# Attention of a fused transformer kernel, written in another order on all engines

### Which function is being tuned?

```python
# h: (32, 114, 256)
h = h + attn(layernorm(h))
h = h + ffn(layernorm(h))

def attn(x):                       # per sequence, one head
    qk = silu(x @ wqk + bqk)       # 128 wide
    q, k = qk * gamma[0] + beta[0], qk * gamma[1] + beta[1]
    v = silu(x @ wv + bv)          # 256 wide
    sim = einsum('bid,bjd->bij', q, k) / S + rel_pos_bias
    a = where(causal, 0.5 * (1 + erf((sim - mu) / (std * sqrt(2)))), 0)
    return einsum('bij,bjd->bid', a, v)

def ffn(x):                        # 8 experts, top 2
    logits = x @ w_router.T
    top_vals, top_idx = top_k(logits, 2)
    rw = softmax(top_vals)
    ...                            # the two experts' SiLU-gated layers, weighted by rw
```

### Which lines change?

All four engines' `attn_step` are rewritten, with steps counted from 0 instead of 2. On TensorE, `scores(g)` now stand in front of `attended(g - 1)` in a step, where before `attended` of the preceding group stood in front of `values` and `scores` of the next; the second half of the values stands behind `attended` and `turn_rows`. On VectorE, `invert` and `weigh` of a group close the step. On TensorE a group g was turned in step g + 2, had its scores in g + 3, `attended` in g + 4 and all of its routing in g + 5; now it is turned in step g - 1, has its scores in g, `attended` in g + 1, `turn_routed` and `router` in g + 2 and `ranks` in g + 3. On ScalarE the load of the Silu table moves from ahead of `query_key_silu` to right behind the Gelu. GpSimd sends 5 and then 3 rows' sets of one group in a step instead of 2 of one and 6 of the next. No arithmetic changes.

```diff
-        LAST_LAG = 5
+        LAST_LAG = 3
+        SENT_FIRST = 5
...
             def query_key_silu(g):
-                act.activation(warm[:, 1:2], minus_half[0:1, 0:1], ACT.Silu)
...
                 act.activation(a_w, a_arg, ACT.Gelu).then_inc(a_er, 1)
+                act.activation(warm[:, 1:2], minus_half[0:1, 0:1], ACT.Silu)
...
 # ScalarE
-            def attn_step(i):
-                if has(i - 2) and i > 2:
-                    rows_turned(i - 2, 0)
-                    rows_turned(i - 2, 1)
-                if has(i - 4):
-                    routed_turned(i - 4, 0)
-                    routed_turned(i - 4, 1)
-                if has(i - 3):
-                    score_gelu(i - 3)
-                if has(i - 2) and i > 2:
-                    query_key_silu(i - 2)
-                if has(i - 3):
-                    gate_values(i - 3, 1)
-                if has(i - 2):
-                    query(i - 2)
-                if has(i - 4):
-                    weight(i - 4)
-                if has(i - 2):
-                    key(i - 2)
-                    gate_values(i - 2, 0)
-                if has(i - 1) and i > 1:
-                    norm_rows(i - 1)
-                if has(i - 3):
-                    routed_norm(i - 3)
+            def attn_step(g):
+                if has(g) and g:
+                    query_key_silu(g)
+                if has(g - 2):
+                    routed_turned(g - 2, 0)
+                    routed_turned(g - 2, 1)
+                if has(g):
+                    query(g)
+                    key(g)
+                if has(g + 1):
+                    norm_rows(g + 1)
+                if has(g - 2):
+                    weight(g - 2)
+                if has(g):
+                    gate_values(g, 0)
+                    score_gelu(g)
+                if has(g + 1):
+                    rows_turned(g + 1, 0)
+                    rows_turned(g + 1, 1)
+                if has(g):
+                    gate_values(g, 1)
+                if has(g - 1):
+                    routed_norm(g - 1)
...
 # GpSimd
-            def attn_step(i):
-                if has(i - 5):
-                    send_rows(i - 5, 6, 8)
-                if has(i):
-                    norm_ahead(i)
-                if i == 2:
+            def attn_step(g):
+                if has(g - 3):
+                    send_rows(g - 3, 0, SENT_FIRST)
+                if has(g + 2):
+                    norm_ahead(g + 2)
+                if g == 0:
                     pool.memset(padbuf[:, :, :], 0.0).then_inc(pad_zero, 1)
-                if has(i - 4):
-                    send_rows(i - 4, 0, 6)
-                if has(i - 2):
-                    routed_scale(i - 2)
+                if has(g - 1):
+                    routed_scale(g - 1)
+                if has(g - 3):
+                    send_rows(g - 3, SENT_FIRST, 2 * GB)
...
 # TensorE
-            def attn_step(i):
-                if has(i - 5):
-                    turn_routed(i - 5, 0)
-                    turn_routed(i - 5, 1)
-                if has(i - 3) and i > 3:
-                    query_key(i - 3)
-                if has(i - 5):
-                    router(i - 5)
-                if has(i - 4):
-                    attended(i - 4, 0)
-                    attended(i - 4, 1)
-                if has(i - 3):
-                    values(i - 3, 0)
-                    scores(i - 3)
-                    values(i - 3, 1)
-                if has(i - 2) and i > 2:
-                    turn_rows(i - 2, 0)
-                if has(i - 5):
-                    ranks(i - 5)
-                if has(i - 2) and i > 2:
-                    turn_rows(i - 2, 1)
-                if has(i - 2):
-                    bias_scores(i - 2)
+            def attn_step(g):
+                if has(g) and g:
+                    query_key(g)
+                if has(g - 2):
+                    turn_routed(g - 2, 0)
+                    turn_routed(g - 2, 1)
+                if has(g - 3):
+                    ranks(g - 3)
+                if has(g):
+                    values(g, 0)
+                if has(g - 2):
+                    router(g - 2)
+                if has(g):
+                    scores(g)
+                if has(g - 1):
+                    attended(g - 1, 0)
+                    attended(g - 1, 1)
+                if has(g + 1):
+                    turn_rows(g + 1, 0)
+                    turn_rows(g + 1, 1)
+                if has(g):
+                    values(g, 1)
+                if has(g + 1):
+                    bias_scores(g + 1)
+
+            bias_scores(0)
...
 # VectorE
-            def attn_step(i):
-                if has(i - 4):
-                    count(i - 4)
-                if has(i - 3):
-                    routed_bias(i - 3)
-                if has(i - 2):
-                    scale_scores(i - 2)
-                if has(i):
-                    norm_ahead_stats(i)
-                if has(i - 4):
-                    place_rows(i - 4)
-                if has(i - 2):
-                    invert(i - 2)
-                if has(i):
-                    norm_bias(i)
-                if has(i - 2):
-                    weigh(i - 2)
-                if has(i - 3):
-                    choose(i - 3)
-                if has(i - 2):
-                    add_attended(i - 2, 0)
-                    add_attended(i - 2, 1)
-                    routed_stats(i - 2)
+            def attn_step(g):
+                if has(g - 3):
+                    place_rows(g - 3)
+                if has(g + 1) and g:
+                    norm_bias(g + 1)
+                if has(g + 2):
+                    norm_ahead_stats(g + 2)
+                if has(g - 2):
+                    choose(g - 2)
+                if has(g):
+                    scale_scores(g)
+                if has(g - 1):
+                    add_attended(g - 1, 0)
+                    add_attended(g - 1, 1)
+                    routed_stats(g - 1)
+                if has(g - 2):
+                    count(g - 2)
+                if has(g - 1):
+                    routed_bias(g - 1)
+                if has(g):
+                    invert(g)
+                    weigh(g)
```

More of the change, by code:

```diff
@@ L913, in _ @@
             text_iterations(text_step)
-            def attn_step(i):
-                if has(i - 2) and i > 2:
-                    rows_turned(i - 2, 0)
-                    rows_turned(i - 2, 1)
-                if has(i - 4):
-                    routed_turned(i - 4, 0)
-                    routed_turned(i - 4, 1)
-                if has(i - 3):
-                    score_gelu(i - 3)
-                if has(i - 2) and i > 2:
-                    query_key_silu(i - 2)
-                if has(i - 3):
-                    gate_values(i - 3, 1)
-                if has(i - 2):
-                    query(i - 2)
-                if has(i - 4):
-                    weight(i - 4)
-                if has(i - 2):
-                    key(i - 2)
-                    gate_values(i - 2, 0)
-                if has(i - 1) and i > 1:
-                    norm_rows(i - 1)
-                if has(i - 3):
-                    routed_norm(i - 3)
-            for i in range(2, GROUPS + LAST_LAG):
-                attn_step(i)
+            def attn_step(g):
[21 more added lines that the diff above has]
+                    routed_norm(g - 1)
+            for g in range(GROUPS + LAST_LAG):
+                attn_step(g)
             def turn(j, k):
@@ L1130, in _ @@
             pool.wait_ge(rows_kept, GROUPS)
-            def attn_step(i):
-                if has(i - 5):
-                    send_rows(i - 5, 6, 8)
-                if has(i):
-                    norm_ahead(i)
-                if i == 2:
-                    pool.memset(padbuf[:, :, :], 0.0).then_inc(pad_zero, 1)
-                if has(i - 4):
-                    send_rows(i - 4, 0, 6)
-                if has(i - 2):
-                    routed_scale(i - 2)
-            for i in range(2, GROUPS + LAST_LAG):
-                attn_step(i)
+            def attn_step(g):
[4 more added lines that the diff above has]
+                if g == 0:
+                    pool.memset(padbuf[:, :, :], 0.0).then_inc(pad_zero, 1)
+                if has(g - 1):
+                    routed_scale(g - 1)
+                if has(g - 3):
+                    send_rows(g - 3, SENT_FIRST, 2 * GB)
+            for g in range(GROUPS + LAST_LAG):
+                attn_step(g)
             def send(j, k):
```

### What does the profiler show before the change?

The page is one execution under the profiler, slowest core; times in us unless marked ns, Lnnn a source line. Parts: engine busy times, 40 slices in busy tenths (PEclk is TensorE's granted clock), DMA queues, the critical chain, the costliest instruction groups (busy, mean ns, idle before and its releaser), DMA issues.

```text
span 1160.9 us, 19799 instructions
## 1 busy us (share of the span) xinstructions
PE 1019.3 (88%) x5646; PEld 818.8 (71%) x5647; DVE 714.1 (62%) x1864; ACT 578.9 (50%) x1273; POOL 601.2 (52%) x662
## 2 busy tenths in 40 slices
PE   5888999999999999998898862999999999999920
PEld 3678999999999999997576641566666666666610
DVE  1666999999999998886666652233333333333337
ACT  1466777877787777664766740222222222222223
POOL 4533776677667767777356565133333333333346
PEclk8998999999999999998978865999999999999965
DMA  9460001000100000120475323122222222222263
GB/s 272 125 182 18 1 1 65 1 1 2 65 1 1 25 1 2 59 61 23 125 283 168 116 60 111 28 45 45 42 45 45 45 45 45 42 45 45 41 151 121
DMA packets 54733, 75.49 MB, mean 65 GB/s; under 512 B 9348, under 2 KB 46978, under 8 KB 52612
## 3 DMA queue, kind: packets, MB, share of 16 engines
q1 hardware_dynamic: 32680, 49.24, 13.5%
q0 software_dynamic: 16640, 18.53, 9.5%
q10 hardware_dynamic: 5340, 6.83, 2.1%
HBM read 45.38 MB, written 29.14 MB: 64 GB/s over the span
## 4 chain that ended last, share of the span: by engine, by line
PE 71%; DVE 7%; POOL 5%; DMA 5%; ACT 5%; issue 5%; SPq 2%; POOLq 0%; ACTq 0%; DVEq 0%
PE bank L1512 19%; PE bank L1224 15%; PE bank L1528 9%; PE bank L1289 7%; PE bank L1284 3%; PE bank L1520 2%; PE bank L1355 2%; PE bank L1367 2%; DMA xtok<-in_tok_emb,tokens_s 2%; PE bank L1272 2%; PE bank L1273 1%; SPq L515 1%; POOL xtok L1002 1%; PE bank L1503 1%; DVE arena_b L1684 1%
## 5 line engine op out<-in xcount | busy, mean ns | idle before, releaser
L1152 POOL DMA_INDIRECT yrows<-arena_b,dest_i x64 | 99.7, 1557 | 273.4 <-ACT arena_b L961 262.2
L1512 PE MATMUL bank<-arena_a,arena_b 128*128 x512 | 236.2, 604 | 0.8 <-ACT arena_b L949 0.6
L1684 DVE SCALAR_TENSOR_TENSOR arena_b<-bank,sml,arena_b 128x304 f32<-128x304 f32 (+2 forms) x384 | 195.3, 522 | 20.0 <-ACT arena_b L742 17.1
L1998 DVE TENSOR_TENSOR arena_b<-bank,arena_b 128x512 f32<-128x512 f32 x64 | 44.3, 692 | 203.0 <-PE bank L1512 203.0
L1512 PEld LDWEIGHTS bank<-arena_a,arena_b 128*128 128x128 f32 x512 | 93.2, 192 | 100.0 <-issue 99.8
L1224 PE MATMUL bank<-xt_hi,w_hi 128*128 128x308 f32 x512 | 159.6, 312 | 3.0 <-DVE arena_b L1684 1.7
L1224 PE MATMUL bank<-xt_hi,w_lo 128*128 128x308 f32 x512 | 156.9, 307 | 0.0
L1224 PE MATMUL bank<-xt_lo,w_hi 128*128 128x308 f32 x512 | 156.6, 306 | 0.0
L1034 POOL TENSOR_TENSOR y_lo<-arena_b,y_hi 128x308 fp32r<-128x308 f32 x128 | 108.9, 864 | 30.8 <-ACT y_hi L766 30.6
L1040 POOL TENSOR_TENSOR u_halves<-arena_b,u_halves 128x308 fp32r<-128x308 f32 x128 | 109.7, 864 | 28.9 <-ACT arena_b L754 28.8
L1528 PE MATMUL bank<-arena_a,arena_b 128*128 x512 | 121.6, 380 | 1.6 <-DVE arena_b L2014 0.9
(11 more groups left out here) (193 smaller groups left out, 2221.7 us busy)
## 6 DMA issues: line engine op xcount, KB each, us to landing
arena_b<-xrows SPq DMA_DIRECT2D x64, 129.5 KB, 2.1
arena_a<-in_w_gate SPq DMA_DIRECT2D x4, 1024.0 KB, 10.4
arena_a<-in_w_up SPq DMA_DIRECT2D x4, 1024.0 KB, 10.4
arena_a<-in_w_down SPq DMA_DIRECT2D x4, 1024.0 KB, 7.6
yrows<-arena_b SPq DMA_DIRECT2D x1, 3648.0 KB, 18.6
h_all<-seq SPq DMA_DIRECT2D x8, 448.0 KB
w_raw<-in_w_in SPq DMA_DIRECT2D x3, 1024.0 KB, 4.7
arena_a<-yrows SPq DMA_DIRECT2D x4, 448.0 KB
```

Source lines behind the costliest of these rows:

```text
L1152: pool.indirect_dma_start(yrows, bass.IndirectOffsetOnAxis(ap=dest_i[:, k:k + 1], axis=0), f_y[k], None, compute_op=ALU.add).then_inc(y_se ...
L1512: mm = pe.matmul(bank[q][:, :], x_gt[k][:, d, :], w[:, d, bass.ds(e * FFN, FFN)], start=(d == 0), stop=(d == DC - 1))
L1684: dve.scalar_tensor_tensor(acc[:, :, back_:TXT], x[:, :, 0:TXT - back_], conv_w(s // GROUPS, c, tap), acc[:, :, back_:TXT], ALU.mult, ALU. ...
L1998: dve.tensor_tensor(f_h, bank[1][:, :], f_sg, ALU.mult).then_inc(f_hh, 1)
```

### How long did it take before?

| | |
|---|---|
| time, median of 3 runs | 1163.66 us (1160.97 to 1164.1) |
| the profiled execution's own time | 1162.72 us |
| its span | 1160.9 us |
| mean granted TensorE clock | 0.929 |
| TensorE busy | 1019.3 us (88%) |
| VectorE busy | 714.1 us (62%) |
| ScalarE busy | 578.9 us (50%) |
| GpSimd busy | 601.2 us (52%) |
| chain of waits, by engine | PE 71%, DVE 7%, POOL 5%, DMA 5%, ACT 5%, issue 5% |

### Faster or slower?

New time over old: 0.9886, so faster.

The changed kernel takes 1149.0 us (median of 4 runs, 1146.21 to 1150.11); the kernel before took 1162.32 us beside it (4 runs, 1158.58 to 1164.1). The ratio is 0.9886, with a 95% interval from 0.9854 to 0.9918: 13.3 us or 1.1% faster.

The account below looks back on a forecast made before the run. Attention was taken as held by TensorE and one latency. Six steps gaining about 3 us each, some 5 us at the start, some 3 us given back in the drain: 1163.7 - 19 = 1145 us, range 1136 to 1156 us.

Parts of the forecast that it names:

- A gap of 2 us before `attended`, and a low clock behind it: Attention step: TensorE stands about 2 us before every `attended`; granted clock 0.59 in the next 3.70 us, 0.80 over the step.
- about 15 us if the clock mostly stays up: Attention stage: forecast length of a step after the change, where one took 18.40 us before.
- about 13 us: Attention step: TensorE's work at full clock, from 16.27 us busy at 0.80.
- That the gap was a wait for the Gelu and the weighing: Before `attended`: TensorE's wait of about 2 us was for the Gelu and weighing of scores it had just made.
- That putting the scores a step ahead of `attended` is what takes it away: TensorE in attention: a whole step between a group's `scores` and `attended` takes the wait of about 2 us off the path.
- A new, shorter wait for the routed norm, under 1 us: Before `turn_routed`: the norm takes 6.3 us, TensorE has about 5.6 us of other work, leaving a gap under 1 us.
- small ones elsewhere: Attention step: further small TensorE gaps besides the one under 1 us at `turn_routed`; no size given.
- Six steady steps at 3 us each: Attention stage: six steady steps gain about 3 us each.
- The first step and group 1 some 5 us earlier: Start of the attention stage: the first step and the earlier start of group 1 gain some 5 us more.
- The drain gives 3 us back: End of attention: some 3 us lost, group 6's rows sent only behind group 7's turn, GpSimd's 16 sends back to back.
- The strongest way to the other side: Attention: new wait nearer 2 us, clock falls, sends delay rsqrt, steps 18.5 us or more, longer drain, 1168 us; slower: chance 0.06.

### Why was the prediction right, and where it was wrong?

**The main cause.** The change is 1.1% faster because TensorE's clock stays up in the attention stage. In five steady steps the same 381 matmuls were busy for 67.14 us at a granted clock of 0.98 where they had been busy for 81.94 us at 0.80; only 2.3 us of the 17.1 us came from idle time. The clock had fallen behind a gap of 2.1 us in front of every `attended`, and that gap is gone. Filling it with needless matmuls, in the kernel before and with nothing else changed, made that kernel faster as well, 1152.2 us beside 1161.0 us. And the gap itself was there because ScalarE made the SiLU of the second half of the values behind the Gelu and a load of the Silu table: with that SiLU alone moved ahead of the Gelu the kernel took 1149.1 us, as much as with the whole change (1149.0 us). How long a gap the clock bears isn't settled by these runs.

**A gap of 2 us before `attended`, and a low clock behind it: right.** Both were read from the trace and both went away; the step needed only that the gap go, whatever ended it. A step of "about 15 us if the clock mostly stays up" was measured at 15.1 us, with 0.98. Full-clock work of "about 13 us" a step was 13.1 to 13.2 us.

**That the gap was a wait for the Gelu and the weighing: wrong.** The weighing was done at 646.73 us, `attended` began at 648.68 us. The missing 1.95 us were the Silu table's load, the query-keys' SiLU and the values' SiLU on ScalarE. Nor had the scores just been made, as the forecast had it: they were scaled at 639.32 us, and ScalarE came to them at 645.50 us. The profile named the gap "issue" and the forecast filled in the nearest producer, instead of looking for each thing that `attended` waits for.

**That putting the scores a step ahead of `attended` is what takes it away: wrong.** The forecast named the order on TensorE as the cure. With this order on TensorE alone the kernel took 1178.6 us, 1.5% slower than before: the next values need the bank that the late SiLU reads, so the wait moved there at its old length, 2.1 us, and two waits of 1.7 us came with it. With everything else of the change but `attended` back ahead of values and scores (and VectorE's adding moved along with it) the kernel took 1151.3 us, its steady steps at full clock. Most of the gain is there without it; that the time came out near the forecast is luck so far as the forecast rested on this order.

**A new, shorter wait for the routed norm, under 1 us: right on average.** It was there in every one of the five steps, 0.98 us on average, 1.5 and 1.4 us in two of them. The forecast had spoken of "small ones elsewhere"; there was one of 0.7 us, the query-keys behind the copy of the turned rows, which on ScalarE stands behind the Silu table's load.

**Six steady steps at 3 us each: right in the sum.** From group 1's to group 7's `attended` it was 108.2 us before and 90.5 us after, 17.7 us: five steps gained 3.4 us each and the sixth 0.6 us.

**The first step and group 1 some 5 us earlier: wrong, it was nothing.** `attended` of group 1 starts at 575.50 us after and 575.52 us before. In the first step VectorE scales the scores behind the statistics of a later group, and ScalarE copies the turned rows only behind the Gelu and the table's load; the query-keys of group 1 start at 556.32 us, where they started at 555.74 us. In the kernel after (L821 is the Gelu, L822 the load of the Silu table, L802 the copy, L1347 the query-keys):

```profile
553.30 0.58 ACT L821 ACTIVATE arena_b<-arena_b 114x456 f32<-114x456 f32 x1 [0.73 <-DVE arena_b L1842]
...
553.91 1.28 ACT L822 ACT_TABLE_LOAD   x1
...
555.31 0.95 ACT L802 ACTIVATE arena_b<-bank 128x456 f32<-128x456 f32 x2
...
556.32 1.80 PE L1347 MATMUL bank<-arena_b,arena_a 128*128 128x456 f32 x4 [1.94 <-ACT arena_b L802]
```

This is the term of the sum that was mis-sized, 5 us for 0 us, and it is most of the difference between the 19 us that were forecast and the 13.3 us that were measured. (The forecast's own terms, 18 and 5 less 3, add up to 20 us and not to 19.)

**The drain gives 3 us back: right in size.** 3.4 us. With the ranks put ahead of the next group's turn, 2.1 us of it went away; the rest lies with GpSimd.

**The strongest way to the other side** was that steps stay at 18.5 us because GpSimd's sends delay the rsqrt (the reciprocal root of the routed norm) and the clock falls behind that wait. The delay showed in two steps. In both, the rsqrt came 1.3 to 1.4 us after its statistics were ready, because GpSimd was still making another group's rsqrt, which itself followed on a send; these are the two waits of 1.5 and 1.4 us. In one of them the clock fell, to 0.90, and the step took 16.98 us; in the other it stayed at 1.00 and the step took 15.4 us.

### What carries over to other kernels?

Where a gap is called "issue", take each thing that the waiting instruction asks for and look up when it ended; the last of them can be a small operation of an engine whose list is in the wrong order, behind a table load. Count a gap on TensorE with the clock that it costs behind it, and compare busy times at equal counts of matmuls: here TensorE stood for 2.2 us in a step before and for 1.7 us after, and yet the step is 3.4 us shorter. An order that looks like the cause in a change over several engines should be tried alone; the scores ahead of `attended` alone made this kernel slower.

### What was not expected of the hardware?

Adding four matmuls to a step made the step shorter: 17.1 us with them (mean of five), 18.5 us without. And the length of the gaps doesn't tell how far the clock falls. With ScalarE's order alone changed, steps with gaps of 0.7 and 0.3 us ran in 14.3 us at full clock and, later, in 17.4 us at 0.80. With the change's `attended` put back ahead of the scores, gaps of 1.55, 0.65 and 0.35 us in a step left the clock at 1.00.

One thing does separate the kernels. In the four whose steady steps average 0.80 to 0.88 (the one before, the filled gap, ScalarE's order alone, TensorE's order alone) the gap comes right behind the router's 16 short products (1.67 us); in the three at 0.98 to 1.00 (the change, the one with `attended` put back, the one with the ranks moved) no gap stands beside them. No run moves the router alone, so this is a guess for the next experiment and not a cause that is shown; and in the change the clock fell once behind a gap that was elsewhere.
